# A factorization machine on one core: its weights loaded by two DMAs of 64 partitions from two queues instead of one of 128

## The chip, the core and the metric

The kernel runs on one core of a Trainium2 chip. The metric is the device time of one execution, in microseconds (us). The profile comes from one execution of its own, whose time is given beside its span (from the first to the last instruction).

## What is computed

The reference is a factorization machine over a binary matrix of 1024 rows (the batch) and 20000 columns (the features), with an embedding of 16 numbers and a bias for each feature:

```python
mask = (x > 0).astype(emb_w.dtype)      # x: 1024 x 20000, int32, zeros and ones
ev = mask @ emb_w                       # emb_w: 20000 x 16
rowsq = jnp.sum(emb_w * emb_w, axis=1)
sum_sq = mask @ rowsq
second = 0.5 * (jnp.sum(ev * ev, axis=-1) - sum_sq)
linear = g_bias + mask @ bias_w         # bias_w: 20000 x 1
return linear + second[:, None]
```

The input `x` has 82 MB, the embeddings and biases 1.4 MB, the output 4 KB.

## The kernel before

The features are cut into 156 tiles of 128, one feature of a tile on each of the 128 partitions, and a rest of 32 features, which lies folded over the partitions. For each tile VectorE turns 1024 int32 values per partition into a bf16 mask (line 125), two tiles at a time, and TensorE multiplies it, in 8 groups of 128 batch rows, with the tile's weights (line 175); all products add up in 8 banks of PSUM (`acc`). The weights are not the embeddings as they come. VectorE first forms, over all tiles at once, the bias minus half of the squared embedding, and splits the 17 numbers of each feature into three bf16 parts, so 51 columns per tile (lines 129 to 136, seven instructions that follow one another). TensorE waits for the last of them (`s_prep`), seeds the banks with the global bias (line 186), multiplies the rest (line 195) and goes into its loop. At the end VectorE adds up the three parts (line 161), squares and sums (lines 166 and 168), and SP stores the result (line 107).

All DMAs of the kernel before are issued by SP, in this order: the weights (line 90), the rest with the first 16 tiles into `x_first` (line 91), then loads of 16 tiles into a ring of three buffers (line 100), of which `x_first` is the first. The raw weights lie in the third buffer of the ring until they are prepared, so the load into it waits for the preparation; each later load waits until VectorE has made the masks of the buffer that it overwrites. The last loads are smaller (12, 8, 4, 2 and 1 tiles), and the last tile comes in three slices (line 104):

```python
sp.dma_start(scratch[:, 0:ROWS * COLS], w_all).then_inc(s_w, 16)
sp.dma_start(x_first[:, :], x_all[:, 0:QCOLS + CHUNK * BATCH]).then_inc(s_x[0], 16)
for d, (s, at, n) in enumerate(LOADS):
    ...
    if d == SLOTS - 1:
        sp.wait_ge(s_prep, PREP_STEPS)
    elif d >= SLOTS and at == 0:
        before = max(e for e in range(d) if LOADS[e][0] == s)
        sp.wait_ge(s_mask, pieces_to[before])
```

`scratch` is a view of the third buffer in fp32; ROWS x COLS is 158 x 17 numbers for each partition. VectorE waits for the weights (`s_w`) ahead of line 129 and for `x_first` ahead of line 139, where it masks the rest. ScalarE does nothing in the kernel before.

Of the kernel before, what the change touches and what calls it, by code (L numbers as in the profile page):

```python
# [6 lines left out]
P = 128  # L7
# [5 lines left out]
COLS = DIM + 1  # L13
PARTS = 3
ROWS = TILES + 2
# [12 lines left out]
def fm_kernel(nc, x_all, w_all, out):  # L28
    fp32, bf16, i32 = mybir.dt.float32, mybir.dt.bfloat16, mybir.dt.int32
    ALU = mybir.AluOpType  # L30
    AX_X = mybir.AxisListType.X

    assert sum(n for _, _, n in LOADS) + 1 == TILES

    pieces, first_tile, pieces_to = [], [], []
    for d, (s, at, n) in enumerate(LOADS):
        first_tile.append(sum(n for _, _, n in LOADS[:d]))
        pieces += [(d, s, at + i, min(PIECE, n - i)) for i in range(0, n, PIECE)]
        pieces_to.append(len(pieces))
    K_LAST = len(pieces)  # L40

    LOOPED = (K_LAST - 2) // MASKS
    assert all(n == PIECE for _, _, _, n in pieces[:LOOPED * MASKS])

    ctx = ExitStack()
    with ctx:
# [3 lines left out]
        def sem(name):  # L50
            return ctx.enter_context(nc.semaphore(name))
# [5 lines left out]
        scratch = slot[SLOTS - 1].bitcast(fp32)  # L57
# [8 lines left out]
        y = sb("y", [P, GROUPS], fp32)  # L66
        acc = ctx.enter_context(nc.psum_tensor("acc", [P, GROUPS, 512], fp32))

        s_w = sem("s_w")
        s_ones = sem("s_ones")  # L70
        s_prep = sem("s_prep")
        s_maskrem = sem("s_maskrem")
# [10 lines left out]
        block = ctx.enter_context(nc.Block(no_gpsimd_drain=True))  # L83

        def in_dram(tile, n):
            return x_all[:, QCOLS + tile * BATCH:QCOLS + (tile + n) * BATCH]

        @block.sync
        def _(sp):
            sp.dma_start(scratch[:, 0:ROWS * COLS], w_all).then_inc(s_w, 16)  # L90
            sp.dma_start(x_first[:, :], x_all[:, 0:QCOLS + CHUNK * BATCH]).then_inc(s_x[0], 16)  # L91
            for d, (s, at, n) in enumerate(LOADS):
                if d == 0:
                    continue
# [5 lines that stand above are left out]
                sp.dma_start(slot[s][:, at * BATCH:(at + n) * BATCH],  # L100
                             in_dram(first_tile[d], n)).then_inc(s_x[d], 16)
            t = TILES - 1
            for n, (g0, g1) in enumerate(SLICES):
                sp.dma_start(slot[1][:, LAST_AT * BATCH + g0 * P:LAST_AT * BATCH + g1 * P],
                             in_dram(t, 1)[:, g0 * P:g1 * P]).then_inc(s_slice[n], 16)
            sp.wait_ge(s_y, 1)
            sp.dma_start(out, y[:, :]).then_inc(s_out, 16)
            sp.wait_ge(s_out, 16)

        @block.gpsimd  # L110
        def _(pool):
            nc.gpsimd.memset(ones[:, :], 1.0).then_inc(s_ones, 1)

        @block.vector
        def _(dve):
            steps = [0]

            def done(ins):

                steps[0] += 1  # L120
                ins.then_inc(s_prep, 1)
                dve.wait_ge(s_prep, steps[0])

            def mask(m, x, cols):
                return nc.vector.tensor_scalar(masks[m][:, cols], x, 0.0, None, ALU.is_gt)  # L125

            dve.wait_ge(s_w, 16)
            emb, lin = raw[:, :, 0:DIM], raw[:, :, DIM:COLS]
            done(nc.vector.tensor_tensor(left[:, :, 0:DIM], emb, emb, ALU.mult))  # L129
            done(nc.vector.tensor_reduce(emb_sq[:, :], left[:, :, 0:DIM], AX_X, ALU.add))  # L130
            done(nc.vector.scalar_tensor_tensor(lin, emb_sq[:, :].unsqueeze(2), -0.5, lin, ALU.mult, ALU.add))  # L131
            high, mid, low = (weights[:, :, part, :] for part in range(PARTS))
            done(nc.vector.tensor_copy(high, raw[:, :, :]))  # L133
            done(nc.vector.tensor_tensor(left[:, :, :], raw[:, :, :], high, ALU.subtract))  # L134
            done(nc.vector.tensor_copy(mid, left[:, :, :]))  # L135
            done(nc.vector.tensor_tensor(low, left[:, :, :], mid, ALU.subtract))  # L136

            dve.wait_ge(s_x[0], 16)
            nc.vector.tensor_scalar(mask_rem[:, :], x_first[:, 0:QCOLS], 0.0, None,  # L139
                                    ALU.is_gt).then_inc(s_maskrem, 1)  # L140
            seen = 0
            for k, (d, s, at, n) in enumerate(pieces):
                if d != seen:
                    dve.wait_ge(s_x[d], 16)
                    seen = d
                if k >= MASKS:
                    dve.wait_ge(s_used, k - MASKS + 1)
                mask(k % MASKS, slot[s][:, at * BATCH:(at + n) * BATCH],
                     slice(0, n * BATCH)).then_inc(s_mask, 1)

            parts = acc[:, :, 0:PARTS * COLS].rearrange("p j (k c) -> p j c k", c=COLS)

            for n, (g0, g1) in enumerate(SLICES):
                dve.wait_ge(s_slice[n], 16)
                nc.vector.tensor_scalar(mask_last[:, g0 * P:g1 * P],  # L155
                                        slot[1][:, LAST_AT * BATCH + g0 * P:LAST_AT * BATCH + g1 * P],
                                        0.0, None, ALU.is_gt).then_inc(s_mask, 1)

            for n, (g0, g1) in ((0, (0, 4)), (2, (4, GROUPS))):
                dve.wait_ge(s_acc, n + 1)  # L160
                nc.vector.tensor_reduce(sums[:, g0:g1, :], parts[:, g0:g1, :, :], AX_X,  # L161
                                        ALU.add).then_inc(s_fin, 1)

            dve.wait_ge(s_fin, 2)
            ev = sums[:, :, 0:DIM]
            nc.vector.scalar_tensor_tensor(ev, ev, 0.5, ev, ALU.mult, ALU.mult).then_inc(s_fin, 1)  # L166
            dve.wait_ge(s_fin, 3)
            nc.vector.tensor_reduce(y[:, :], sums[:, :, :], AX_X, ALU.add).then_inc(s_y, 1)  # L168
# [76 lines left out]
```

## Time and profile before

| | |
|---|---|
| median of 3 runs | 201.94 us (201.68 to 202.15) |
| profiled execution | 201.7 us, of which the span is 199.9 us |
| VectorE busy | 107.1 us |
| TensorE busy | 69.0 us, at full granted clock |
| moved from memory | 83.30 MB, 417 GB/s over the span |

Busy times are those of instructions on the engine; registers, semaphores and the issuing of DMAs are not counted. An instruction's row names its line, its engine, its operation, what it writes and from what. A queue of an engine (SPq, DVEq, ACTq) shows what its sequencer does: issues, semaphores, drains. A DMA's row under SPq is its issue alone; its landing is told apart from it. In tables of stretches, the DMA share is the mean busy share of 16 DMA engines, with each packet counted where it begins, so that it can exceed 1.

### The profile page before, as it was taken

What the parts mean: (1) busy time and instruction counts of PE and PEld (TensorE: products, weight loads), DVE (VectorE), ACT (ScalarE), POOL (GpSimd) and SP (SyncE); (2) the same over time, 40 slices, a digit from 0 to 9 for tenths busy, and PEclk for the clock granted to TensorE, in tenths of its full rate; (3) what the DMA queues carried; (4) which work ended last, traced back from release to release, by engine and by line L of the source; (5) the groups of instructions that cost most, each with busy time, mean ns of one, the idle gap of its engine ahead of it and who ended that gap; (6) DMA issues with size and microseconds to landing.
All of it is one profiled execution on the core that took longest, in us unless ns stands there. A gap on an engine that the chain in (4) does not pass through costs nothing.

```text
span 199.9 us, 2991 instructions
## 1 busy us (share of the span) xinstructions
PE 69.0 (34%) x1264; PEld 58.1 (29%) x1264; DVE 107.1 (54%) x93; POOL 0.4 (0%) x5
## 2 busy tenths in 40 slices
PE   0000137304710570067007600750175027337363
PEld 0000036204610460055006500640164026325253
DVE  0699379108900980197029602950494059267795
POOL 0000000000000000000000000000000000000000
DMA  6999999999999999999999999999999999999990
GB/s 217 484 426 426 426 459 459 446 420 472 472 420 420 420 420 420 420 420 420 420 420 498 446 408 472 472 420 433 420 420 420 420 452 393 413 420 436 408 390 26
DMA packets 2721, 83.31 MB, mean 417 GB/s; under 512 B 416, under 2 KB 672, under 8 KB 928
## 3 DMA queue, kind: packets, MB, share of 16 engines
q1 hardware_dynamic: 2720, 83.30, 96.9%
q14 instruction: 1, 0.01, 0.0%
HBM read 83.30 MB, written 0.00 MB: 417 GB/s over the span
## 4 chain that ended last, share of the span: by engine, by line
DMA 82%; DVE 15%; PE 1%; SPq 1%; issue 0%
DMA x_ring<-x_all 82%; DVE masks L125 14%; PE acc L175 1%; SPq L91 0%; DVE sums L161 0%; SPq L90 0%; SPq L100 0%; DVE sums L166 0%; DVE y L168 0%
## 5 line engine op out<-in xcount | busy, mean ns | idle before, releaser
L175 PE MATMUL acc<-weights,masks 128*128 (+1 forms) x1240 | 67.6, 222 | 101.6 <-DVE masks L125 101.6
L175 PEld LDWEIGHTS acc<-weights,masks 128*128 128x128 bf16 x1240 | 57.1, 120 | 112.0 <-issue 111.5
L125 DVE TENSOR_SCALAR masks<-x_ring 128x2048 bf16<-128x2048 int32 (+1 forms) x50 | 57.4, 1214 | 56.4 <-DMA x_ring<-x_all 56.2
L125 DVE TENSOR_SCALAR masks<-x_first 128x2048 bf16<-128x2048 int32 x28 | 32.3, 1224 | 23.0 <-DMA x_first<-x_all 23.0
L186 PE MATMUL acc<-weights,ones 1*128 1x51 bf16 x8 | 0.5, 216 | 22.0 <-DVE weights L136 22.0
L186 PEld LDWEIGHTS acc<-weights,ones 1*128 1x128 bf16 x8 | 0.4, 113 | 22.0 <-DVE weights L136 22.0
L129 DVE TENSOR_TENSOR x_ring<-x_ring 128x2528 f32<-128x2528 f32 x1 | 2.8, 2793 | 6.7 <-DMA x_ring<-w_all 6.7
L134 DVE TENSOR_TENSOR x_ring<-x_ring,weights 128x2686 f32<-128x2686 f32 x1 | 3.0, 2957 | 0.0
L136 DVE TENSOR_TENSOR weights<-x_ring,weights 128x2686 bf16<-128x2686 f32 x1 | 3.0, 2957 | 0.0
L130 DVE TENSOR_REDUCE emb_sq<-x_ring 128x158 f32<-128x2528 f32 x1 | 2.8, 2786 | 0.0
L139 DVE TENSOR_SCALAR mask_rem<-x_first 128x256 bf16<-128x256 int32 x1 | 0.3, 293 | 4.5 <-DMA x_first<-x_all 4.5
L195 PE MATMUL acc<-weights,mask_rem 32*128 32x51 bf16 x8 | 0.3, 216 | 4.4 <-DVE mask_rem L139 4.4
L135 DVE CAST weights<-x_ring 128x2686 bf16<-128x2686 f32 x1 | 1.6, 1565 | 0.0
L133 DVE CAST weights<-x_ring 128x2686 bf16<-128x2686 f32 x1 | 1.6, 1560 | 0.0
L195 PEld LDWEIGHTS acc<-weights,mask_rem 32*128 32x128 bf16 x8 | 0.2, 104 | 4.5 <-issue 4.5
L155 DVE TENSOR_SCALAR mask_last<-x_ring 128x512 bf16<-128x512 int32 (+2 forms) x3 | 0.9, 336 | 0.0
L161 DVE TENSOR_REDUCE sums<-acc 128x68 f32<-128x204 f32 x2 | 0.7, 370 | 0.0
L175 PE MATMUL acc<-weights,mask_last 128*128 128x51 bf16 x8 | 0.7, 223 | 0.0
L175 PEld LDWEIGHTS acc<-weights,mask_last 128*128 128x128 bf16 x8 | 0.5, 113 | 0.2 <-DVE mask_last L155 0.2
L131 DVE SCALAR_TENSOR_TENSOR x_ring<-emb_sq,x_ring 128x158 f32<-128x158 f32 x1 | 0.4, 438 | 0.0
L168 DVE TENSOR_REDUCE y<-sums 128x8 f32<-128x136 f32 x1 | 0.3, 295 | 0.0
L166 DVE SCALAR_TENSOR_TENSOR sums<-sums 128x128 f32<-128x128 f32 x1 | 0.3, 291 | 0.0
(5 smaller groups left out, 0.6 us busy)
## 6 DMA issues: line engine op xcount, KB each, us to landing
x_first<-x_all SPq DMA_DIRECT2D x1, 8320.0 KB, 25.2
x_ring<-x_all SPq DMA_DIRECT2D x1, 6144.0 KB, 44.0
x_first<-x_all SPq DMA_DIRECT2D x1, 4096.0 KB, 34.3
x_ring<-x_all SPq DMA_DIRECT2D x1, 2048.0 KB, 19.9
x_ring<-w_all SPq DMA_DIRECT2D x1, 1343.0 KB, 5.9
x_ring<-x_all SPq DMA_DIRECT2D x1, 1024.0 KB, 22.0
x_ring<-x_all SPq DMA_DIRECT2D x1, 512.0 KB, 22.8
x_ring<-x_all SPq DMA_DIRECT2D x1, 256.0 KB, 23.0
```

What stands on the lines that cost most here:

```text
L125: return nc.vector.tensor_scalar(masks[m][:, cols], x, 0.0, None, ALU.is_gt)
L129: done(nc.vector.tensor_tensor(left[:, :, 0:DIM], emb, emb, ALU.mult))
L130: done(nc.vector.tensor_reduce(emb_sq[:, :], left[:, :, 0:DIM], AX_X, ALU.add))
L133: done(nc.vector.tensor_copy(high, raw[:, :, :]))
L134: done(nc.vector.tensor_tensor(left[:, :, :], raw[:, :, :], high, ALU.subtract))
L135: done(nc.vector.tensor_copy(mid, left[:, :, :]))
L136: done(nc.vector.tensor_tensor(low, left[:, :, :], mid, ALU.subtract))
L155: nc.vector.tensor_scalar(mask_last[:, g0 * P:g1 * P], slot[1][:, LAST_AT * BATCH + g0 * P:LAST_AT * BATCH + g1 * P], 0.0, None, ALU.is_gt ...
L161: nc.vector.tensor_reduce(sums[:, g0:g1, :], parts[:, g0:g1, :, :], AX_X, ALU.add).then_inc(s_fin, 1)
L175: last = nc.tensor.matmul(acc[:, j, 0:PARTS * COLS], mask[:, j * P:(j + 1) * P], w, start=False, stop=stop)
L186: nc.tensor.matmul(acc[:, j, 0:PARTS * COLS], ones[:, :], weights[0:1, TILES + 1, :, :].rearrange("p k c -> p (k c)"), start=True, stop=Fa ...
L195: nc.tensor.matmul(acc[:, j, 0:PARTS * COLS], mask_rem[rows, j % per * P:(j % per + 1) * P], weights[rows, TILES, :, :].rearrange("p k c - ...
```

## The change

The one load of the weights becomes two. SP's queue loads partitions 0 to 63, ScalarE's queue partitions 64 to 127; each has a semaphore of its own, and VectorE waits for both. The order of everything else on SP's queue stays.

```diff
-        s_w = sem("s_w")
+        s_w_low = sem("s_w_low")
+        s_w_high = sem("s_w_high")
...
         @block.sync
         def _(sp):
-            sp.dma_start(scratch[:, 0:ROWS * COLS], w_all).then_inc(s_w, 16)
+            sp.dma_start(scratch[0:P // 2, 0:ROWS * COLS], w_all[0:P // 2, :]).then_inc(s_w_low, 16)
             sp.dma_start(x_first[:, :], x_all[:, 0:QCOLS + CHUNK * BATCH]).then_inc(s_x[0], 16)
...
+        @block.scalar
+        def _(act):
+            act.dma_start(scratch[P // 2:P, 0:ROWS * COLS], w_all[P // 2:P, :]).then_inc(s_w_high, 16)
+
...
-            dve.wait_ge(s_w, 16)
+            dve.wait_ge(s_w_low, 16)
+            dve.wait_ge(s_w_high, 16)
```

## Rows read from the trace of the kernel before

**Rows 1.** The page: span, busy time of the engines, DMA queue.
```profile
span 199.9 us, 2991 instructions
PE 69.0 (34%) x1264; PEld 58.1 (29%) x1264; DVE 107.1 (54%) x93; POOL 0.4 (0%) x5
...
q1 hardware_dynamic: 2720, 83.30, 96.9%
```

**Rows 2.** The chain that ended last: start us, us, what.
```profile
by line: DMA x_ring<-x_all 82.0%; DVE masks L125 14.5%; PE acc L175 0.9%; issue 0.3%; SPq L91 0.2%; DVE sums L161 0.2%; SPq L90 0.2%; SPq L100 0.2%; DVE sums L166 0.2%; DVE y L168 0.1%
...
1.65 44.05 DMA x_ring<-x_all
...
54.97 48.77 DMA x_ring<-x_all
...
171.77 21.99 DMA x_ring<-x_all
193.76 0.02 issue
193.78 1.24 DVE masks L125
```

**Rows 3.** Stretches of the span: busy us, clock, DMA share, GB/s.
```profile
0.00:1.60 1.60, 0.00 (x0) 0.00 (x0) 0.00 (x0) 0.41 (x5) 1.00 0.00 0
1.60:5.00 3.40, 0.00 (x0) 0.00 (x0) 0.00 (x0) 0.00 (x0) 1.00 0.91 319
5.00:9.00 4.00, 0.00 (x0) 0.00 (x0) 2.32 (x1) 0.00 (x0) 1.00 1.10 472
9.00:22.00 13.00, 0.00 (x1) 0.01 (x1) 12.73 (x7) 0.00 (x0) 1.00 1.00 430
22.00:46.00 24.00, 7.79 (x144) 6.45 (x144) 9.70 (x10) 0.00 (x0) 1.00 1.04 449
46.00:190.00 144.00, 55.83 (x1024) 47.16 (x1024) 74.84 (x66) 0.00 (x0) 1.00 0.99 430
...
195.80:199.90 4.10, 1.12 (x20) 0.84 (x17) 2.08 (x7) 0.00 (x0) 1.00 0.02 2
...
1.60:195.80 194.20, 67.83 (x1248) 57.30 (x1248) 104.97 (x87) 0.00 (x0) 1.00 1.00 429
```

**Rows 4.** SP's queue in order of time: start us, us, what.
```profile
0.74 0.38 SPq L90 DMA_DIRECT2D x_ring<-w_all  x1
1.17 0.42 SPq L91 DMA_DIRECT2D x_first<-x_all  x1
...
35.91 0.33 SPq L100 DMA_DIRECT2D x_first<-x_all  x1
```

**Rows 5.** Semaphore instructions at the block's edges: ns min/median/max, first and last start.
```profile
L46 ACTq EVENT_SEMAPHORE  x2: 17/17/17, 0.8 to 199.9; - x2
...
L46 DVEq EVENT_SEMAPHORE  x2: 21/21/21, 198.1 to 199.9; - x2
```

**Rows 6.** DMA issues: KB, us from issue to landing.
```profile
x_ring<-w_all SPq DMA_DIRECT2D x1, 1343.0 KB, 5.9
```

**Rows 7.** VectorE in order of time: start us, us, what, idle time before.
```profile
6.68 2.79 DVE L129 TENSOR_TENSOR x_ring<-x_ring 128x2528 f32<-128x2528 f32 x1 [6.68 <-DMA x_ring<-w_all]
...
18.98 2.96 DVE L136 TENSOR_TENSOR weights<-x_ring,weights 128x2686 bf16<-128x2686 f32 x1
26.46 0.29 DVE L139 TENSOR_SCALAR mask_rem<-x_first 128x256 bf16<-128x256 int32 x1 [4.52 <-DMA x_first<-x_all]
26.67 9.22 DVE L125 TENSOR_SCALAR masks<-x_first 128x2048 bf16<-128x2048 int32 x8
45.72 9.22 DVE L125 TENSOR_SCALAR masks<-x_ring 128x2048 bf16<-128x2048 int32 x8 [9.84 <-DMA x_ring<-x_all]
```

**Rows 8.** SP's waits: for what, us in total, times, longest.
```profile
SPq L100 <- DVE weights L136: 19.8, 1, 19.8
```

## The prediction

> **What bounds the kernel now.** I read the page first, for the span and the busy shares; then the chain of work that ended last; then stretches of the DMA stream; then the start, queue by queue; last the waits of VectorE.
>
> The page [rows 1] shows VectorE busy for 54% of the span, TensorE for 34%, and the one hardware queue's packets for 96.9% of what sixteen engines could do. Nothing that computes is near its limit; the transfers are. The chain [rows 2] says it in its own way: 82% of the span is the wait for a load of `x_all`. The reader should not take its pieces at face value. A load issued at 54.97 us lands 48.77 us later not because it needs that long, but because two other loads stand ahead of it in the queue. What the chain means is that the next bytes are always already queued.
>
> The stretches [rows 3] test that. From 1.6 us, when the first bytes move, to 195.8 us the engines move 429 GB/s on average, at a share of 1.00, and from 9 us to 190 us no stretch falls below 430 GB/s. Before 1.6 us nothing moves; behind 195.8 us only the small output does. So the time is 1.6 us of start, 194.2 us of an unbroken stream, and 4.1 us of tail. The tail hangs on the last landings [rows 2]: VectorE's mask at 193.78 us starts 0.02 us after a load lands, and the last products and sums follow in fixed steps. If the stream ends later by some amount, the end is later by that amount; if it loses time anywhere, nothing gives it back.
>
> **The change, part by part.** It touches the first DMA alone.
>
> *The issue.* SP now spends 0.38 us on issuing the weights and turns to `x_first` at 1.17 us [rows 4]. With half the rows the first issue may be as short as the 0.33 us of a later load [rows 4], so `x_first` is queued at most 0.05 us earlier, behind weights that keep the engines occupied until long after. Value: nothing, from 0 to 0.05 us, covered by the weights' own transfer.
>
> *ScalarE's issue.* It does nothing in the kernel before, but its queue is part of the program: it reaches the barrier at the block's end at 0.8 us [rows 5], so nothing holds it up before that. So its half can be issued next to SP's, at about 0.75 us. If both queues need one after the other, the second half is issued 0.38 us later; the first half is still moving then. Nothing is queued behind it on ScalarE, and at the end ScalarE's queue has been empty for 190 us. Value: nothing.
>
> *The bytes.* The weights are 1343 KB either way [rows 6]. At the stream's 429 GB/s they occupy the engines for 1343 x 1.024 / 429 = 3.2 us. That term doesn't vanish: it is taken from the same engines, only by two queues. Sixteen more completion updates (one DMA more) come on top of 2720 packets; they cost too little to matter.
>
> *The start-up loss.* Here alone the change can gain on the stream. Between 1.6 and 9 us the engines move 3.4 x 319 + 4.0 x 472 = 2970 KB [rows 3]; at 429 GB/s it would have been 3175 KB. The missing 200 KB are 0.47 us. Two queues that feed the engines at once could at best recover all of that, at worst none; the nearest row for the transfer itself is the same load of the same bytes, so I take none and keep -0.5 us as the lower end.
>
> *The rate of the halves.* No row shows a load of 64 partitions. The lower bound of its cost is zero: the same rows of the same length, both halves in flight at once. The upper bound is that the halves pass as if one waited for the other, each at half of the stream's rate, so that the weights take 6.4 us instead of 3.2: 3.2 us lost. I take zero, since all 128 rows are still on order from the start and the nearest row, the load before, is just that; but the upper end stays in the range, as nothing behind it would hide it.
>
> A rule of the Trainium skill speaks against the change. Its page "SBUF — State Buffer" (section "Door 1: The DMA port swizzle (why [64,N] ≈ [32,N])") states that 64 adjacent partitions reach only 8 of the 16 ports through which transfers write; and under "Can I just issue two DMAs to hit both halves?" that two concurrent transfers to the two halves came out only 6% better than one. By its 196 GB/s for 64 partitions plus those 6%, the weights would take an estimated 6.6 us in place of 3.2, some 3.4 us more. Nothing in the trace before bears on it, as every load there spans 128 partitions.
>
> *The wait.* VectorE waits for two semaphores in place of one: one more semaphore instruction, which takes 21 ns on VectorE's queue [rows 5]. It and any late landing fall into slack. The preparation ends at 21.94 us, and VectorE then idles 4.52 us for `x_first` [rows 7]. Behind that is more: the load that waits for the preparation (SP's third of `x_all`, 19.8 us of waiting [rows 8]) is issued at about 22 us, while the load ahead of it keeps the queue filled until 45.70 us [rows 2]. So the weights could land up to 23 us later before the queue ran dry. Once that load is queued, its 8192 KB fill another 19.6 us, so the next issue, at 35.91 us, has 29 us to spare, and VectorE needs only 9.22 us for each such load [rows 7].
>
> **The sum** against the profiled execution: 201.7 us, of which 199.9 are the span and 1.8 lie around it; terms 0 + 0 + 0 + 0 + 0 = 201.7 us. The median of the runs shown is 0.24 us higher, 201.94 us; so I say 201.9 us. About 0.2%, 0.4 us, is what a measurement can tell from no change: the three runs spread from 201.68 to 202.15 us.
>
> **The rivals.**
>
> *Slower: the halves run below the stream's rate.* Place: the engines, from 1.6 us until the weights have passed. For it: the stretch up to 5 us is already the slowest of the stream (319 GB/s [rows 3]), so this load is the one that feels its start; and the stream has no slack. Against it: the halves are on order together, so at any time rows of both can be written, and as soon as one queue reaches `x_first`, rows of all partitions are in the mix. Price: 3.2 us times the share of the rate lost; it decides from 12% (0.4 us). Half of the full loss gives 201.9 + 1.6 = 203.5 us, the full one 205.1 us. What speaks against it only makes it smaller, and what is left falls on a stream that hides nothing, so it gets a large chance: 0.36. The rule of the Trainium skill named above (SBUF — State Buffer) would make this case the likeliest.
>
> *Faster: the start-up loss shrinks.* For it: the 0.47 us are there. Against: to count, nearly all must come back, and on the engine that ends last. It gives 201.4 to 201.5 us; chance 0.13.
>
> *The second half comes late.* ScalarE's rows would then alternate with the long rows of `x_first` and the weights would land some us later. For it: only the order of issue. The price is zero up to 23 us, as worked out above: 201.9 us. It belongs to the no-change case, as does the case that the weights land no sooner than now, 5.9 us behind their issue [rows 6].
>
> *Slower otherwise:* a second queue costs something at the start or end, around the span; 202.4 us or a little more, chance 0.05.
>
> **How the numbers follow.** No change 0.46 (201.9 us; its own range 201.5 to 202.3), slower 0.36 + 0.05 = 0.41, faster 0.13. The range: below, 201.4, all of the start-up loss regained and little beneath it (0.06 left out); above, 204.2, seven tenths of the full loss of the halves (0.11 left out).
>
> **What would show it.** Right: the stretch from 1.6 to 9 us moves about 2970 KB again, the first VectorE instruction starts at 6.7 us give or take 2, `x_first`'s first use stays at 26.5 us, the last landing that a mask waits for stays at 193.8 us, the stream's rate stays 429 GB/s. The slower rival: the stretch to 5 us well below 319 GB/s, `x_first` landing 0.4 to 3.2 us later, and every later landing by the same amount. The faster one: all landings earlier by up to 0.5 us. I am wrong if `x_first` lands at another time than now by more than 0.4 us, or if the landings agree and the time around the span differs.

## The result and the profile after

The changed kernel takes 205.23 us (median of 5 runs, 205.10 to 205.56) against 201.94 us before: 1.017 times as long, 95% interval 1.0158 to 1.0181. That is 3.3 us slower, 1.0 us above the forecast range and at the full price of the rival "the halves run below the stream's rate" (205.1 us). The profiled execution took 205.15 us, 203.4 of them its span; 1.75 us lie around the span, as before. The whole loss is in the span.

The page after: the span, the busy times, and now two hardware queues (q1 is SP's, q10 ScalarE's).

```profile
span 203.4 us, 2993 instructions
PE 69.0 (34%) x1264; PEld 58.1 (29%) x1264; DVE 107.1 (53%) x93; POOL 0.4 (0%) x5
...
q1 hardware_dynamic: 2656, 82.61, 95.4%
q10 hardware_dynamic: 80, 0.69, 1.4%
```

No engine computes longer than in [rows 1]. The two queues together still fill 96.8% of the engines' time: they are as busy as before, for 3.5 us more, with the same bytes. The stretches say where (columns as in [rows 3]).

```profile
1.60:5.00 3.40, 0.00 (x0) 0.00 (x0) 0.00 (x0) 0.00 (x0) 1.00 0.94 212
5.00:9.00 4.00, 0.00 (x0) 0.00 (x0) 0.00 (x0) 0.00 (x0) 1.00 0.98 254
9.00:22.00 13.00, 0.00 (x0) 0.00 (x0) 9.33 (x5) 0.00 (x0) 1.00 1.03 423
...
46.00:190.00 144.00, 54.07 (x992) 45.67 (x992) 71.70 (x63) 0.00 (x0) 1.00 0.99 428
```

From 1.6 to 9 us the engines now move 3.4 x 212 + 4.0 x 254 = 1737 KB, where it was 2973 KB [rows 3]: 1236 KB short, 2.9 us of the stream at 429 GB/s. The share is 0.94 and 0.98, so the engines are not waiting for work; they are slow at it. Later stretches up to 190 us are within about 2% of [rows 3], and the lost time is never made up.

The DMA queues of single stretches give the time of one row of the weights. A line has the number of packets that begin in the stretch, their MB, and their time as a share of sixteen engines' time. After, from 1.6 to 4.4 us and then from 4.4 to 6.7 us:

```profile
q1 hardware_dynamic: 60, 0.64, 101.4%
...
q10 hardware_dynamic: 42, 0.45, 88.7%
q1 hardware_dynamic: 20, 0.04, 9.8%
```

and before, from 3 to 5 us:

```profile
q1 hardware_dynamic: 73, 0.78, 94.5%
```

Before, a row took 0.945 x 16 x 2.0 / 73 = 0.41 us. After, it takes 1.014 x 16 x 2.8 / 60 = 0.76 us in the first stretch and 0.887 x 16 x 2.3 / 42 = 0.78 us in the second. And the two halves are not served side by side: until 4.4 us every packet that begins is of SP's queue, 60 of its 64 rows. Then come ScalarE's; the 20 packets of q1 beside them are SP's last 4 rows and 16 completions of a few bytes. The issues were side by side; the landings are 5.9 and 11.7 us later.

```profile
x_first<-x_all SPq DMA_DIRECT2D x1, 8320.0 KB, 28.3
...
x_ring<-w_all ACTq DMA_DIRECT2D x1, 671.5 KB, 11.7
x_ring<-w_all SPq DMA_DIRECT2D x1, 671.5 KB, 5.9
```

SP's own issues got longer, not shorter (compare [rows 4]):

```profile
0.74 0.55 SPq L91 DMA_DIRECT2D x_ring<-w_all  x1
1.35 0.57 SPq L92 DMA_DIRECT2D x_first<-x_all  x1
```

VectorE in order of time (compare [rows 7]; lines moved on by 5 or 6):

```profile
12.54 2.79 DVE L135 TENSOR_TENSOR x_ring<-x_ring 128x2528 f32<-128x2528 f32 x1 [12.54 <-DMA x_ring<-w_all]
...
24.84 2.96 DVE L142 TENSOR_TENSOR weights<-x_ring,weights 128x2686 bf16<-128x2686 f32 x1
29.78 0.29 DVE L145 TENSOR_SCALAR mask_rem<-x_first 128x256 bf16<-128x256 int32 x1 [1.98 <-DMA x_first<-x_all]
...
49.06 9.23 DVE L130 TENSOR_SCALAR masks<-x_ring 128x2048 bf16<-128x2048 int32 x8 [9.86 <-DMA x_ring<-x_all]
```

The preparation starts 5.86 us later, and that costs nothing: behind it VectorE still waits 1.98 us for `x_first`. What costs is that `x_first` itself is there 3.3 us later (29.78 against 26.46 us), the next load as well (49.06 against 45.72 us), and so on to the end.

### The profile page after: what moved, and what is told of

It is laid out like the page before. It is cut to its first block, busy times and chain, and to the rows that moved or that the text cites. A ratio compares the mean times of both kernels' runs of the same rounds, so it can differ in the third digit from the quotient of the medians.

```text
span 203.4 us, 2993 instructions
## 1 busy us (share of the span) xinstructions
PE 69.0 (34%) x1264; PEld 58.1 (29%) x1264; DVE 107.1 (53%) x93; POOL 0.4 (0%) x5
## 4 chain that ended last, share of the span: by engine, by line
DMA 83%; DVE 14%; SPq 1%; issue 0%; PE 0%
DMA x_ring<-x_all 83%; DVE masks L130 14%; SPq L101 1%; SPq L92 0%; SPq L91 0%; SPq L105 0%; DVE sums L167 0%; PE acc L181 0%; DVE mask_last L161 0%; DVE sums L172 0%; DVE y L174 0%
## 6 DMA issues: line engine op xcount, KB each, us to landing
x_ring<-w_all ACTq DMA_DIRECT2D x1, 671.5 KB, 11.7
```

## Experiments

Theory H, from this profile and the rule that the prediction weighed: a load of partitions 0 to 63, or of 64 to 127, moves at half of the stream's rate, whichever queue issues it, and the two halves do not overlap. Rival Q: the second queue costs the time. Rival C: a load is slow in proportion to how few partitions it has. The first two edits below are made on the changed kernel, the others on the kernel before; each computes the whole result.

**One queue, two halves.** The changed kernel, with ScalarE's DMA moved to SP:

```diff
             sp.dma_start(scratch[0:P // 2, 0:ROWS * COLS], w_all[0:P // 2, :]).then_inc(s_w_low, 16)
+            sp.dma_start(scratch[P // 2:P, 0:ROWS * COLS], w_all[P // 2:P, :]).then_inc(s_w_high, 16)
...
-            act.dma_start(scratch[P // 2:P, 0:ROWS * COLS], w_all[P // 2:P, :]).then_inc(s_w_high, 16)
```

Expected: 

> The two halves of 64 partitions, both issued by SP, one behind the other; ScalarE issues nothing. Theory H (a load of partitions 0 to 63, or 64 to 127, moves at half of the stream's rate, whichever queue it comes from): still 3.3 us slower than before, about 205.2 us, and first stretch of 1.6 to 9 us at about 235 GB/s. Theory Q (the second queue costs the time): back to 201.9 us and about 400 GB/s.

Measured: 204.96 us, 1.0151 (1.0134 to 1.0168) times the kernel before. Its stretches:

```profile
1.60:5.00 3.40, 0.00 (x0) 0.00 (x0) 0.00 (x0) 0.00 (x0) 1.00 0.96 218
5.00:9.00 4.00, 0.00 (x0) 0.00 (x0) 0.00 (x0) 0.00 (x0) 1.00 1.15 292
```

Without a second queue the loss is still 3.2 us. Q falls; the cut at partition 64 is enough.

**Two queues, cut along the columns.**

```diff
-            sp.dma_start(scratch[0:P // 2, 0:ROWS * COLS], w_all[0:P // 2, :]).then_inc(s_w_low, 16)
+            sp.dma_start(scratch[:, 0:ROWS * COLS // 2], w_all[:, 0:ROWS * COLS // 2]).then_inc(s_w_low, 16)
...
-            act.dma_start(scratch[P // 2:P, 0:ROWS * COLS], w_all[P // 2:P, :]).then_inc(s_w_high, 16)
+            act.dma_start(scratch[:, ROWS * COLS // 2:ROWS * COLS],
+                          w_all[:, ROWS * COLS // 2:ROWS * COLS]).then_inc(s_w_high, 16)
```

Expected: 

> Two queues as in the change, but cut along the columns: SP loads columns 0 to 1342 and ScalarE columns 1343 to 2685 of all 128 partitions. Theory H: no loss, 201.9 us, at most 0.3 us off for twice as many and shorter rows. Theory Q: still slower by about 3.3 us, 205.2 us.

Measured: 201.88 us, 1.0004 (0.9994 to 1.0013). The stretches up to 9 us are those of [rows 3] to about 5%:

```profile
1.60:5.00 3.40, 0.00 (x0) 0.00 (x0) 0.00 (x0) 0.00 (x0) 1.00 0.90 303
5.00:9.00 4.00, 0.00 (x0) 0.00 (x0) 1.78 (x1) 0.00 (x0) 1.00 1.10 469
```

Two DMAs of the same bytes from the same two queues cost nothing when each spans all partitions. They gain nothing either: the start-up loss that the faster rival wanted back stays where it was.

**A middle piece and two outer ones**, on SP's queue, in the kernel before:

```diff
-        s_w = sem("s_w")
+        s_w = {p0: sem(f"s_w{p0}") for p0, _ in ((32, 96), (0, 32), (96, 128))}
...
-            sp.dma_start(scratch[:, 0:ROWS * COLS], w_all).then_inc(s_w, 16)
+            for p0, p1 in ((32, 96), (0, 32), (96, 128)):
+                sp.dma_start(scratch[p0:p1, 0:ROWS * COLS], w_all[p0:p1, :]).then_inc(s_w[p0], 16)
...
```

VectorE waits for all three pieces.

Expected: 

> SP loads the weights in three pieces: partitions 32 to 95, then 0 to 31, then 96 to 127. Theory H in the form of the Trainium skill (SBUF, port swizzle: 32 to 95 reaches all ports, each outer piece half of them): the middle piece costs nothing, the two outer ones 1.6 us, so 203.5 us. Theory C (any load of 64 or fewer partitions is slow for being small, by its share of the partitions): middle half rate, outer quarter rate, so 1.6 + 4.8 = 6.4 us lost, 208.3 us.

Measured: 204.41 us, 1.0124 (1.0108 to 1.0141), a loss of 2.6 us where H said 1.6 and C 6.4. The queue from 3 to 3.8 us (the middle piece), and from 4.6 to 5.6 us (outer pieces; 13 of the 39 packets are completions of a few bytes, which leaves 26 rows):

```profile
q1 hardware_dynamic: 25, 0.27, 90.0%
...
q1 hardware_dynamic: 39, 0.28, 126.1%
```

The rows of the middle 64 partitions take 0.90 x 16 x 0.8 / 25 = 0.46 us, those of the outer pieces take 1.261 x 16 x 1.0 / 26 = 0.78 us. So 64 partitions are not slow as such: 32 to 95 run near the full rate, 0 to 63 at half.

**Four quarters.** The same edit with (0, 32), (32, 64), (64, 96), (96, 128).

Expected: 

> SP loads the weights as four pieces of 32 partitions, in order. Theory H with the skill's ports (32 partitions reach as many ports as 64): loss as with halves, 3.2 us, 205.2 us. Theory C (rate in proportion to the partitions, a quarter of the stream's): 9.6 us lost, 211.5 us.

Measured: 204.60 us, 1.0135 (1.0118 to 1.0151), 2.8 us lost:

```profile
1.60:5.00 3.40, 0.00 (x0) 0.00 (x0) 0.00 (x0) 0.00 (x0) 1.00 1.03 237
5.00:9.00 4.00, 0.00 (x0) 0.00 (x0) 0.00 (x0) 0.00 (x0) 1.00 1.11 276
```

Quarters cost what halves cost, a little less even. C falls: half of the partitions does not mean half of the rate.

**A large load in halves.** The weights whole; the second load of 16 tiles (8192 KB, rows of 64 KB, in the middle of the stream) cut in two on SP's queue:

```diff
+                cuts = ((0, 64), (64, 128)) if d == 1 else ((0, P),)
+                for p0, p1 in cuts:
-                sp.dma_start(slot[s][:, at * BATCH:(at + n) * BATCH],
-                             in_dram(first_tile[d], n)).then_inc(s_x[d], 16)
+                    sp.dma_start(slot[s][p0:p1, at * BATCH:(at + n) * BATCH],
+                                 in_dram(first_tile[d], n)[p0:p1, :]).then_inc(s_x[d], 16)
...
```

VectorE waits for both halves.

Expected: 

> The weights in one piece as before; the second load of 16 tiles (8192 KB) cut into two halves of 64 partitions, both on SP's queue. Theory H (each half moves at half of the stream's rate): 8192 KB at 215 in place of 430 GB/s, 19.5 us lost, 221 us; the stretch between 26 and 65 us at about 215 GB/s. If the loss were a matter of the start of the kernel or of short rows, nothing would be lost here: 202 us.

Measured: 223.71 us, 1.108 (1.1058 to 1.1102), 21.8 us lost. The stretch from 30 to 66 us, first of the kernel before, then of this one:

```profile
30.00:66.00 36.00, 12.25 (x226) 10.31 (x224) 16.03 (x15) 0.00 (x0) 1.00 1.00 431
```

```profile
30.00:66.00 36.00, 5.86 (x111) 4.90 (x108) 6.47 (x6) 0.00 (x0) 1.00 1.01 213
```

431 against 213 GB/s, at the same share of busy engines. It is neither the start nor the short rows; the price grows with the bytes.

**The same load with its middle in one piece**: cuts at (32, 96), (0, 32), (96, 128).

Expected: 

> The same load cut into partitions 32 to 95, then 0 to 31, then 96 to 127, all on SP's queue. Theory H in the form of the skill's ports (SBUF, port swizzle): the middle at the full rate, the outer pieces at half, 9.8 us lost, 211.5 us, plus some for the passage to the next load. Theory C (the rate falls with the number of partitions): middle half, outer pieces a quarter, 39 us lost, 241 us. If every load of 64 or fewer runs at half rate: 19.5 us lost, 221 us.

Measured: 212.99 us, 1.0549 (1.0523 to 1.0574), 11.1 us lost, half of the run before. The stretch of the middle piece, then that of the outer ones, then 3 us behind them:

```profile
25.50:35.30 9.80, 5.52 (x104) 4.60 (x104) 8.36 (x9) 0.00 (x0) 1.00 1.09 441
35.30:54.50 19.20, 1.75 (x32) 1.47 (x32) 1.07 (x1) 0.00 (x0) 1.00 0.96 201
54.50:57.50 3.00, 0.00 (x0) 0.00 (x0) 0.00 (x0) 0.00 (x0) 1.00 1.10 350
```

The same 4 MB take 9.8 us as partitions 32 to 95 and twice that as the rest; the loss is 1.3 us above the 9.8 us that H gave. By the port table of the Trainium skill (SBUF — State Buffer, "Door 1: The DMA port swizzle (why [64,N] ≈ [32,N])"), partitions 0 to 31 and 0 to 63 reach the same 8 of 16 ports, 64 to 127 the other 8, and 32 to 95 all 16. This trace agrees, with 441 GB/s for the middle piece and 201 GB/s for the outer ones. So the prediction's "64 adjacent partitions" went too far: it is these two ranges.

Every cut between partitions also divides the rows in memory at the same place, so no run tells the sending end from the receiving one. The rows of `w_all` lie 10.7 KB apart and those of `x_all` 640 KB, and the same partitions are slow in both; that speaks for the receiving end, but it is an argument and not a test.

**ScalarE alone.** The weights in one load of 128 partitions from ScalarE's queue, SP starts with `x_first`:

```diff
-            sp.dma_start(scratch[:, 0:ROWS * COLS], w_all).then_inc(s_w, 16)
...
+        @block.scalar
+        def _(act):
+            act.dma_start(scratch[:, 0:ROWS * COLS], w_all).then_inc(s_w, 16)
```

Expected: 

> The weights in one load of 128 partitions, issued by ScalarE, while SP starts with x_first. The predicted slack says: the weights land some us later (10 to 20 us, if the two queues take turns), VectorE's preparation with them, and the end stays at 201.9 us. If a late landing of the weights costs time, the end moves by the delay of the first masks.

Measured: 201.83 us, 0.9996 (0.9986 to 1.0005).

```profile
17.17 2.79 DVE L132 TENSOR_TENSOR x_ring<-x_ring 128x2528 f32<-128x2528 f32 x1 [17.17 <-DMA x_ring<-w_all]
...
32.47 0.29 DVE L142 TENSOR_SCALAR mask_rem<-x_first 128x256 bf16<-128x256 int32 x1
...
65.73 9.23 DVE L128 TENSOR_SCALAR masks<-x_ring 128x2048 bf16<-128x2048 int32 x8 [10.13 <-DMA x_ring<-x_all]
```

The weights land 10.5 us later than before, the first mask is made 6 us later, and at 65.73 us VectorE waits 10.13 us for its load again. The slack of the prediction holds, for a delay almost twice that of the change; the 23 us that it allowed were not tried. From 5 to 9 us the two queues share the engines, and rows of the weights take 0.240 x 16 x 4.0 / 38 = 0.40 us, where it was 0.41:

```profile
q1 hardware_dynamic: 34, 1.13, 65.5%
q10 hardware_dynamic: 38, 0.41, 24.0%
```

**A large load in halves on two queues.** Why do two halves in flight together not fill each other's gaps? The second load of 16 tiles again, its lower half on SP's queue, its upper on ScalarE's:

```diff
-                sp.dma_start(slot[s][:, at * BATCH:(at + n) * BATCH],
-                             in_dram(first_tile[d], n)).then_inc(s_x[d], 16)
+                p1 = P // 2 if d == 1 else P
+                sp.dma_start(slot[s][0:p1, at * BATCH:(at + n) * BATCH],
+                             in_dram(first_tile[d], n)[0:p1, :]).then_inc(s_x[d], 16)
...
+        @block.scalar
+        def _(act):
+            act.wait_ge(s_x[0], 16)
+            act.dma_start(slot[1][P // 2:P, 0:CHUNK * BATCH],
+                          in_dram(CHUNK, CHUNK)[P // 2:P, :]).then_inc(s_high, 16)
...
```

Expected: 

> The second load of 16 tiles cut into its halves, the lower on SP's queue, the upper on ScalarE's, issued when x_first has landed, so that both are in flight together with long rows. If all engines serve the two queues in the same turn, the halves never overlap: 19.5 us lost as on one queue, 221 us. If they drift apart, halves of both kinds are written at once: between 0 and 10 us lost, 202 to 212 us.

Measured: 222.58 us, 1.1024 (1.1002 to 1.1046), 20.7 us lost. Its queues from 33.5 to 38 us, and from 38.5 to 43 us:

```profile
q10 hardware_dynamic: 16, 1.05, 109.1%
...
q1 hardware_dynamic: 16, 1.05, 109.2%
```

In each stretch exactly 16 rows begin, all of one queue: first 16 of ScalarE's, then 16 of SP's, each 1.091 x 16 x 4.5 / 16 = 4.9 us long. In the kernel before, from 30 to 40 us, such a row takes 1.044 x 16 x 10 / 69 = 2.42 us:

```profile
q1 hardware_dynamic: 69, 4.52, 104.4%
```

So the engines take their turns between the queues nearly together. The 16 beginnings of the first stretch lie between 34.4 and 36.1 us and a row takes 4.9 us, so most of the time all 16 write the same half. That the other half's capacity lies idle meanwhile is the reading that fits H; no row shows it by itself.

## Why the prediction was wrong

Wrong was the term *The rate of the halves*: I took zero and kept 3.2 us as the upper end. The measured loss is 3.3 us in the runs and 3.5 us in the span. What I had named as the upper bound, the halves one after the other at half rate, is in the main what happened. A row of the weights takes 0.76 to 0.78 us in place of 0.41, in both halves; at that, 8 rows for each of 16 engines make 8 x 0.36 = 2.9 us, as the missing bytes do. The runs with one queue and two halves, with the cut along the columns, with a middle piece, and with the large load in both cuts show that what counts is whether a load lies within partitions 0 to 63 or 64 to 127, and not the number of DMAs, of rows or of queues.

The reason that I gave against it fails at the same place: "rows of both can be written" at any time. It took orders for transfers. At least 60 of the 64 rows of SP's half had begun before ScalarE's first, and where the queues alternate (the large load on two queues), the engines do so nearly in step. My second reason, that rows of all partitions are in the mix as soon as one queue reaches `x_first`, came late and did not help: SP's queue reached it when its half was done, at half rate, and 42 rows of ScalarE's had begun by then. The queues of the changed kernel from 6.8 to 10.9 us, then the queue of the kernel before from 9 to 22 us:

```profile
q1 hardware_dynamic: 32, 1.06, 82.1%
q10 hardware_dynamic: 20, 0.21, 18.4%
```

```profile
q1 hardware_dynamic: 168, 5.59, 99.6%
```

In the mix a row of the weights takes 0.184 x 16 x 4.1 / 20 = 0.60 us, still above 0.41, and a piece of `x_first` (33 KB) 0.821 x 16 x 4.1 / 32 = 1.68 us, where it takes 0.996 x 16 x 13.0 / 168 = 1.23 us in the stream. Two such pieces for each engine are another 0.9 us.

The rule of the Trainium skill that the prediction weighed (SBUF — State Buffer, "Can I just issue two DMAs to hit both halves?") made the time an estimated 3.4 us longer; the runs agree, with 3.3 us. I let a row of another form (128 partitions) stand for the form in question and set it above a rule on just that form. The row could not speak on it: a trace in which every load spans all partitions neither bears out nor denies what half a load does.

The range fell short for the same reason: it ended at seven tenths of the full loss, where nothing in the mechanism asks for a part of it.

The other steps, one by one:
- *What bounds the kernel*: right. A time lost in the first 9 us arrives whole at the end; landings at 29.8 and 49.1 us are 3.3 us late, and so is the end.
- *The bytes* stay the same: right. *The issue* was mis-sized: 0.55 us in place of 0.33 to 0.38, and `x_first` is issued 0.18 us later. It is covered by the weights' transfer, as argued. *ScalarE's issue* came at 0.7 us beside SP's, as expected.
- *The wait* and its slack: right in the end, wrong in the landing. I expected the first VectorE instruction within 2 us of 6.7 us; it came at 12.54 us, still free. The experiment with ScalarE alone shows the slack for 17.17 us, no further.
- *The start-up loss*: none of it came back with the cut along the columns. In the change itself it can't be told apart from the loss of the halves.

What stays open: the losses are not just those of doubled rows. They exceed them by 1.0 us with the middle piece of the weights, 1.3 us with that of the large load and 2.3 us with its halves, while the quarters lose 0.4 us less. For the large load in halves the trace shows where. Its queue from 29 to 64 us (112 rows and 16 completions) and from 65 to 68 us (16 completions and the first 16 rows of the next load, which spans all partitions):

```profile
q1 hardware_dynamic: 128, 7.34, 101.7%
...
q1 hardware_dynamic: 32, 1.05, 101.0%
```

A row of a half takes 1.017 x 16 x 35 / 112 = 5.08 us, 0.24 more than twice 2.42; with 7 such rows for each engine that is 1.7 us. A first row of the next load takes 1.010 x 16 x 3.0 / 16 = 3.03 us, another 0.6 us. So the excess lies in the rows of the halves themselves and in the passage to the load behind them. Why these rows are slower, and why the quarters cost less, no run shows.

## What to carry to other kernels

Where a stream of DMAs sets the time, don't cut a load at partition 64: cut it along its columns, so that each piece spans all partitions. Two queues in flight together did not mend it here, since the engines took their turns nearly in step; and a late landing that has slack is free, while a slow one in a full stream is not. When a rule speaks on just the form that a change brings in, and no row has that form, the rule is the nearest evidence.

## What the runs showed of the hardware

- Partitions 32 to 95 load at 441 GB/s, 0 to 31 with 96 to 127 at 201 GB/s (the large load with a whole middle): which 64 partitions counts, not how many.
- Four loads of 32 partitions are no slower than two of 64 (2.8 against 3.2 us lost).
- Two queues that share the engines with rows over all partitions lose nothing (ScalarE alone), and the same two queues with a half each lose about as much as one queue does (the large load, 20.7 against 21.8 us): 16 rows of one queue, then 16 of the other.
- Issuing the load of partitions 0 to 63 took SP 0.55 us, that of all 128 partitions 0.38 us; the load of 128 partitions issued right behind it took 0.57 against 0.42 us.
